# Row maxima placed by DMA, one pool of PSUM banks, and a new schedule in a vision tower on eight cores

### What does this kernel compute?

```python
tokens = patches @ W_map.T + b_map            # 196 x 768, then class token, positions
x = (tokens - mean) / sqrt(var + eps) * ln_w + ln_b        # over the whole image
att = softmax(q @ k.T / 4)                    # q, k, v: per head, 16 x 16 weights
h = concat(cls_tok, tokens + att @ v)
h = h + fixed_point_attention(layernorm(h))   # no softmax, rounded to 1/256 at each step
h = h + top2_of_8_experts(layernorm(h))
```

### Which lines change?

One DMA for each pair of heads and each head of it writes the 99 x 2 negated maxima as one row of the stacked q; the parts, transposes and copies go. For that the rows of an image are dealt to the two tiles alternately in the softmax stage (row 2r + t instead of 99t + r), so a partition's two maxima are neighbours in the row. The eight PSUM banks become one pool, of which a step takes one bank or an aligned pair. The first image's token product is made in two halves over the contraction, each as soon as its half of the patches is there. The plan has new durations, ranks and settings.

```diff
-MAX_HIGH, MAX_LOW = 32, 33
+MAX_ROW = 32
...
-    add("embed.ptok0", "PE", (1770, 1858), "load.low0 load.low1 setup.low_map0 setup.low_map1", "G", "embed.tok")
-    add("embed.ptok1", "PE", (1770, 1858), "embed.ptok0")
+    add("embed.ptok0", "PE", (1770, 1858), "load.low0 setup.low_map0 load.low1@1", "G", "embed.tok")
+    add("embed.ptok1", "PE", (1770, 1858), "load.low1 setup.low_map1 embed.ptok0")
...
-            add(f"soft.mx{p}", "DVE", (890, 982), f"soft.pmx{p} " + (f"soft.n2_{g - 2}" if g >= 2 else f"soft.n2_{g + 1}-1"))
-        either(f"soft.n1_{g}", {"DVE": (80, 187), "ACT": (114, 226)}, f"soft.mx{2 * g} soft.mx{2 * g + 1} "
-            + (f"soft.pnm{g - 2}" if g >= 2 else f"soft.pnm{g + 1}-1"))
-        add(f"soft.n2_{g}", "DVE", (88, 178), f"soft.n1_{g}")
-        add(f"soft.pnm{g}", "PE", (310, 550), f"soft.n2_{g}", "G", f"soft.nmb{g}")
-        either(f"soft.nma{g}", {"DVE": (480, 575), "ACT": (397, 502)}, f"soft.pnm{g}")
-        either(f"soft.nmb{g}", {"DVE": (490, 587), "ACT": (397, 502)}, f"soft.nma{g}")
+            add(f"soft.mx{p}", "DVE", (890, 982), f"soft.pmx{p} move.max{p}-{D_MAX}")
+            add(f"move.max{p}", "SP", (900, 3600), f"soft.mx{p}")
         for p in (2 * g, 2 * g + 1):
-            add(f"soft.psc{p}", "PE", (262, 444), f"soft.nmb{g}", "S", f"soft.p{p}")
+            add(f"soft.psc{p}", "PE", (262, 444), f"move.max{p}", "S", f"soft.p{p}")
...
-BANKS = {"G": 4, "S": 2}
+BANKS = 8
...
+                    emptied = [0.0 if h is None else end.get(steps[h][2], math.inf) for h in holders]
+                    if fills == "S":
+                        at, slot = min((max(emptied[b:b + 2]), b) for b in range(0, banks, 2))
+                    else:
+                        _, _, slot = min((max(at + self.WAKE[e], start), -emptied[b ^ 1], b) for b, at in enumerate(emptied))
+                        at = emptied[slot]
...
+            def maxima_to_rows(i, p):
+
+                sp.wait_ge(*done(f"soft.mx{p}", i))
+                for h in (0, 1):
+                    row = h * PART + MAX_ROW
+                    sp.dma_start(stA[row:row + 1, p // 2, 0, p % 2, :].bitcast(F32),
+                                 nm[:, i % D_MAX, p, h, :].bitcast(F32)).then_inc(maxima_moved[i % D_MAX][p], 16)
...
-                pe.wait_ge(*done(f"soft.nma{g}", i))
-                pe.wait_ge(*done(f"soft.nmb{g}", i))
+                pe.wait_ge(*maxima_placed(i, p))
                 s = vacant(f"soft.psc{p}", i)
                 for t in (0, 1):
                     for h in (0, 1):
                         rows = slice(h * PART, (h + 1) * PART)
-                        last = mm(s[0:T, h, t * ROWS:(t + 1) * ROWS], stA[rows, g, 1, pair, tile_rows(t)],
+                        last = mm(s[0:T, h, t * ROWS:(t + 1) * ROWS], stA[rows, g, 1, pair, soft_rows(t)],
                                   stA[rows, g, 0, pair, :], start=True, stop=True)
```

More of the change, by code:

```diff
@@ L1 @@
+import math
 from contextlib import ExitStack
@@ L43 @@
 UNIT = 2 * RT
-D_XT, D_TOK, D_STACK, D_V, D_H, D_H2, D_ROWS, D_XTC, D_ACC, D_HM, D_PARTS, D_HIGH, D_XP = 2, 3, 2, 2, 3, 2, 3, 2, 2, 2, 4, 2, 3
+D_XT, D_TOK, D_STACK, D_V, D_H, D_H2, D_ROWS, D_XTC, D_ACC, D_HM, D_PARTS, D_HIGH, D_XP, D_MAX = 2, 3, 2, 2, 3, 2, 3, 2, 2, 2, 4, 2, 3, 2
 def units_of(images):
@@ L87, in step_table @@
     for k in (0, 1):
-        add(f"load.x{k}", "SP", (600, 3800), f"load.high{k}-{D_XT} load.low{k}-{D_XT} setup.addends@1 setup.rest@2")
+        add(f"load.x{k}", "SP", (600, 3800), f"load.high{k}-{D_XT} load.low{k}-{D_XT} {'setup.x1@first' if k else ''} setup.addends@1 setup.rest@2")
         either(f"load.high{k}", {"ACT": (585, 690), "DVE": (680, 770)}, f"load.x{k} embed.ptok1-1")
         either(f"load.low{k}", {"POOL": (1320, 1360), "DVE": (690, 780)}, f"load.high{k}")
-    add("embed.ptok0", "PE", (1770, 1858), "load.low0 load.low1 setup.low_map0 setup.low_map1", "G", "embed.tok")
-    add("embed.ptok1", "PE", (1770, 1858), "embed.ptok0")
+    add("embed.ptok0", "PE", (1770, 1858), "load.low0 setup.low_map0 load.low1@1", "G", "embed.tok")
+    add("embed.ptok1", "PE", (1770, 1858), "load.low1 setup.low_map1 embed.ptok0")
     add("embed.tok", "DVE", (478, 575), f"embed.ptok1 setup.addend soft.H-{D_TOK}")
@@ L129, in step_table @@
         either(f"soft.z{g}", {"ACT": (232, 345), "DVE": (274, 365)}, f"soft.pz{g} soft.pzt-1")
-    add("soft.pzt", "PE", (950, 1180), "soft.z0 soft.z1 soft.z2 setup.wv", "S", "soft.hm")
+    add("soft.pzt", "PE", (1000, 1200), "soft.z0 soft.z1 soft.z2 setup.wv", "S", "soft.hm")
     add("soft.rden", "DVE", (225, 315), "soft.pzt")
@@ L139, in step_table @@
     add("qkv.rstd", "POOL", (675, 710), "qkv.var")
-    add("qkv.x2a", "DVE", (590, 680), "qkv.rstd qkv.pxT-1")
-    add("qkv.x2", "DVE", (275, 368), "qkv.x2a")
-    either("qkv.twice", {"ACT": (160, 280), "DVE": (120, 215)}, "qkv.x2")
+    add("qkv.x2a", "DVE", (580, 674), "qkv.rstd qkv.pxT-1")
+    add("qkv.x2", "DVE", (265, 361), "qkv.x2a")
+    either("qkv.twice", {"ACT": (200, 315), "DVE": (142, 237)}, "qkv.x2")
     add("qkv.pxT", "PE", (350, 573), "qkv.twice", "G", "qkv.xT")
@@ L179, in step_table @@
     add("route.rstd", "POOL", (665, 700), "route.var")
-    add("route.x3", "DVE", (590, 680), "route.rstd route.pxT-1")
-    either("route.twice", {"ACT": (160, 280), "DVE": (120, 215)}, "route.x3")
+    add("route.x3", "DVE", (580, 674), "route.rstd route.pxT-1")
+    either("route.twice", {"ACT": (200, 310), "DVE": (132, 227)}, "route.x3")
     add("route.pxT", "PE", (411, 670), "route.twice", "G", "route.xT")
@@ L211, in step_table @@
     for name, engine, took, after in (
-            ("W_map0", "DMA", (3900, 3900), ""), ("W_map1", "DMA", (3500, 3500), "setup.W_map0"), ("addends", "DMA", (5500, 5500), "setup.W_map1"),
-            ("Wa", "DMA", (1200, 1200), "setup.addends"), ("rest", "DMA", (8000, 8000), "setup.Wa"), ("W_e", "DMA", (9000, 9000), "load.x1--3"),
+            ("x1", "DMA", (0, 4900), ""),
+            ("W_map0", "DMA", (4700, 4700), ""), ("W_map1", "DMA", (4100, 4100), "setup.W_map0"), ("addends", "DMA", (3400, 3400), "setup.W_map1"),
+            ("Wa", "DMA", (2000, 2000), "setup.addends"), ("rest", "DMA", (7500, 7500), "setup.Wa"), ("W_e", "DMA", (9000, 9000), "load.x1--3"),
             ("addend", "DVE", (476, 569), "setup.addends"),
-            ("place", "POOL", (1800, 1850), "setup.addends"), ("low_rows", "DVE", (200, 283), "setup.addends"),
+            ("place", "POOL", (1650, 1700), "setup.addends"), ("low_rows", "DVE", (200, 283), "setup.addends"),
             ("b16", "ACT", (1050, 1175), "setup.rest"), ("wp16", "ACT", (580, 690), "setup.b16"), ("bp16", "ACT", (260, 373), "setup.wp16"),
@@ L225, in step_table @@
     once.append(("setup.wqk", {"ACT": (590, 695)}, None, None, ["setup.pwa"]))
-    once.append(("setup.place_v", {"POOL": (330, 360)}, None, None, ["setup.pwa"]))
-    once.append(("setup.pwv", {"PE": (350, 500)}, "G", "setup.wv", ["setup.place_v"]))
-    once.append(("setup.wv", {"ACT": (900, 1000)}, None, None, ["setup.pwv"]))
+    once.append(("setup.place_v", {"POOL": (180, 203)}, None, None, ["setup.pwa"]))
+    once.append(("setup.pwv", {"PE": (420, 565)}, "G", "setup.wv", ["setup.place_v"]))
+    once.append(("setup.wv", {"ACT": (780, 860)}, None, None, ["setup.pwv"]))
     for w, loaded, copied, rounded, taken, bias in (("b", "setup.b16 setup.bias", (574, 677), (370, 460), (670, 760), (1340, 1438)),
@@ L249 @@
 ODD_TILE = [f"experts.{step}{u}" for step in ("pe", "acc") for u in range(1, NE, 2)] + ["experts.logit1"]
-BANKS = {"G": 4, "S": 2}
-LATE_IN_PAIRS, LATE_UNITS = [f"experts.pe{u}" for u in (2, 3, 6, 7)], 3
+BANKS = 8
 class Plan:
     WAKE = {"PE": 50, "ACT": 25, "DVE": 25, "POOL": 67, "SP": 60, "DMA": 0}
+    BEGIN = {"POOL": 8450.0}
     FILLER, KEPT_FREE, FILLED = 170.0, 100.0, 1.0
[L263 to L293, removed]
@@ new lines @@
+    SWITCH, STAY, LEAN = 95.0, 0.0, {"DVE": 289.22}
+    STAGGER, WINDOW = 49911.69, 100.0
+    BACK = {"move": -277463.25, "setup": 689972.64, "load": 424928.46, "embed": -638.51, "soft": -157425.56, "qkv": -16365.16, "fixed": -112602.12,
+            "route": 290324.88, "experts": 579471.67}
+    EXTRA = {"move.qk": -14138.45, "move.heads": 518982.95, "move.rows": -56941.59, "qkv.hi": 1117568.05, "qkv.lo": -150798.99,
+             "setup.high0_e": -4106.9, "setup.middle_e": 210456.53, "setup.high1_e": 580850.98, "setup.low0_e": -773426.33, "setup.low1_e": 163124.76,
+             "setup.bias0_e": -294391.85, "setup.bias1_e": 237523.82, "load.x": 278326.4, "load.high": 218748.53, "load.low": -379176.82,
+             "embed.ptok": 566572.97, "embed.tok": 8088.74, "embed.psum": 245893.87, "embed.negmean": -145815.74, "embed.sq": -346637.22,
+             "embed.psq": -80911.24, "embed.var": -100276.54, "embed.rstd": 107072.81, "embed.xc": -170444.32, "embed.xw": -4764.27,
```

(145 more changed lines are left out.)

16 lines of the change are left out of this document (5 added, 11 removed).

### What does the profiler show before the change?

The page is one execution under the profiler, slowest core; times in us unless marked ns, Lnnn a source line. Parts: engine busy times, 40 slices in busy tenths (PEclk is TensorE's granted clock), DMA queues, the critical chain, the costliest instruction groups (busy, mean ns, idle before and its releaser), DMA issues.

```text
span 324.6 us, 8553 instructions; the slowest of 8 cores (316.6 to 324.6 us)
## 1 busy us (share of the span) xinstructions
PE 303.3 (93%) x3016; PEld 247.4 (76%) x3016; DVE 261.4 (81%) x665; ACT 195.7 (60%) x381; POOL 76.7 (24%) x126
## 2 busy tenths in 40 slices
PE   8898996999999989999899799999899899999995
PEld 8896864778878867787588587677677678789895
DVE  3449899459888896788899999888977669788897
ACT  2159678628588778788954875668786372640200
POOL 7532540004432050220401431112401003001210
PEclk9999859559999999999999999999999999999999
DMA  7938320000546223220330004303442244101000
GB/s 176 288 102 260 82 78 0 2 0 8 108 64 126 45 36 39 50 48 22 47 80 9 3 2 58 67 12 37 83 58 54 50 56 94 45 3 39 6 27 29
DMA packets 29028, 19.41 MB, mean 60 GB/s; under 512 B 21787, under 2 KB 25975, under 8 KB 28987
## 3 DMA queue, kind: packets, MB, share of 16 engines
q1 hardware_dynamic: 28987, 18.87, 28.2%
HBM read 13.99 MB, written 3.65 MB: 54 GB/s over the span
## 4 chain that ended last, share of the span: by engine, by line
PE 53%; DVE 17%; issue 12%; ACT 7%; DMA 6%; SPq 3%; POOL 1%; DVEq 0%; ACTq 0%; POOLq 0%
PE G L1216 9%; PE S L1116 4%; PE G L1042 3%; DVE acc L1703 3%; PE G L1246 3%; PE S L1205 3%; PE S L1194 3%; PE S L1237 3%; PE G L1279 3%; DVE nm L1512 3%; PE S L1171 2%; DMA XT<-x_dram 2%; PE G L1054 2%; DVE stA L1499 2%; PE G L1092 2%
## 5 line engine op out<-in xcount | busy, mean ns | idle before, releaser
L1512 DVE TENSOR_REDUCE nm<-S 99x4 f32<-99x788 f32 x48 | 45.9, 972 | 4.4 <-PE S L1171 4.2
L1305 ACT ACTIVATE S<-S 99x792 int16<-99x792 f32 x48 | 39.3, 831 | 12.6 <-PE S L1205 12.3
L1344 ACT ACTIVATE PA<-S 99x792 f32<-99x792 f32 x48 | 38.7, 830 | 6.8 <-PE S L1194 5.9
L1499 DVE SCALAR_TENSOR_TENSOR stA<-hiA,Wa,S 128x396 fp32r<-128x396 f32 x48 | 29.3, 621 | 6.1 <-ACT hiA L1305 5.5
L1703 DVE SCALAR_TENSOR_TENSOR acc<-G,gate,acc 128x192 f32<-128x192 f32 x71 | 29.0, 415 | 4.1 <-PE G L1096 2.4
L1279 PE MATMUL G<-ones 99*99 99x99 f32 x242 | 30.2, 281 | 1.1 <-POOL ones L1789 1.1
L660 DVE CAST SB<-S 99x792 f32<-99x792 int16 x41 | 24.4, 599 | 7.5 <-ACT S L1305 3.4
L1279 PEld LDWEIGHTS G<-ones 99*99 99x99 f32 x242 | 27.2, 192 | 3.3 <-POOL ones L1789 1.1
L1054 PE MATMUL G<-W_map_high,XT_high 128*99 128x192 f32 x96 | 26.3, 274 | 1.4 <-DVE XT_low L663 1.4
L1216 PE MATMUL G<-PA,xp 99*32 99x198 f32 x384 | 24.5, 372 | 0.9 <-DVE negmean L1468 0.6
L1055 PE MATMUL G<-W_map_low,XT_high 128*99 128x192 f32 x96 | 25.1, 261 | 0.0
(11 more groups left out here) (210 smaller groups left out, 767.5 us busy)
## 6 DMA issues: line engine op xcount, KB each, us to landing
stB<-heads_scratch SPq DMA_DIRECT2D x128, 37.1 KB, 2.1
XT<-x_dram SPq DMA_DIRECT2D x16, 294.0 KB, 3.6
heads_scratch<-parts SPq DMA_DIRECT2D x16, 148.5 KB, 6.0
SB<-w_e_dram SPq DMA_DIRECT2D x1, 1536.0 KB
out_dram<-acc SPq DMA_DIRECT2D x6, 192.0 KB, 2.0
PA<-wmap_dram SPq DMA_DIRECT2D x2, 288.0 KB, 4.6
PA<-w_b_dram SPq DMA_DIRECT2D x1, 576.0 KB
rows<-H SPq DMA_DIRECT2D x4, 74.2 KB
```

The costliest lines, as they stand in the source:

```text
L1305: return nc.scalar.activation(dst, src, ACT.Copy, scale=scale)
L1344: nc.scalar.activation(PA[0:T, (PAIRS * i + p) % D_PARTS].rearrange("p h c r -> p h (c r)"), bank(f"soft.psc{p}", i)[0:T, :, 0:2 * ROWS], ...
L1499: v.scalar_tensor_tensor(stA[:, g, s], hiA[:, (GROUPS * i + g) % D_HIGH, :, columns], low_rows[:, s:s + 1], bank(f"soft.pqk{g}", i)[:, :, ...
L1512: v.tensor_reduce(nm[:, (GROUPS * i + g) % 2, pair], scores[:, :, :, 1:], AX.X, ALU.max, negate=True)\
```

### What were the times without the change?

| what | value |
|---|---|
| time, median of 3 | 329.63 us |
| profiled execution: its own time | 326.39 us |
| profiled execution: span of the slowest core | 324.6 us |
| spans of the eight cores | 316.6 to 324.6 us |
| TensorE busy (fillers included) | 303.3 us, 93% |
| VectorE busy | 261.4 us, 81% |
| ScalarE busy | 195.7 us, 60% |
| GpSimd busy | 76.7 us, 24% |

### What did the forecast say?

TensorE was taken to bound the kernel, VectorE close behind. Savings of 9.9 us transposes, 1 us banks, 1 us start and 2 us shorter VectorE waits, given as 13.9 us, took 329.6 to 316 us, range 307 to 326.

### What happened to the run time?

Faster: a run takes 1.0% less time than it did.

The change makes the kernel 1.0% faster, which is within 2% but clear of the noise: the ratio to the kernel before is 0.990, 95% interval 0.9872 to 0.9927 (medians 327.37 us against 328.41 us, 21 executions each). Of the 328.4 us that is 3.3 us. The prediction was 316 us; the measured time lies outside its range. The ratio compares undisturbed executions, which leaves out 11 of the 21 after, the profiled one among them; the medians of all differ by 1.0 us only.

The account below looks back on a forecast made before the run.

Parts of the forecast that it names:

- what replaces them, 96 small transfers, loads neither engine: Maxima to scores: the 96 transfers replacing transposes, parts and copies load neither VectorE nor ScalarE; no cost was summed.
- the 2.1 us to landing: Maxima to scores: transfers of the heads land in 2.1 us today, so the new way grows little.
- the 2.3 us of the old way: Maxima to scores: four small operations and a group of transposes take some 2.3 us with their waits.
- The strongest rival: Transfer queue: maxima wait behind head loads, 2 to 3 us an image, about 20 us, 336 us; slower-than-2% chance 0.05.
- 9.9 us of transposes: TensorE: removing the 96 transposes of the maxima, 0.10 us each, saves 9.9 us at full clock.
- 2 us of shorter waits: TensorE's waits for VectorE shorten by 2 us as VectorE loses 14.3 us of parts and copies.
- The pool, the start and the new order: PSUM banks and kernel start: common pool gives the schedule room, 1 us; halved first product counted at 1 us.
- I let that stay as it is: Granted clock, at 0.66 to 0.83 between 30 and 80 us, was assumed unchanged; no term in the sum.

### Why was the prediction wrong?

The forecast was 316 us from 329.6 us, 13.9 us less; measured was a ratio of 0.990, 3.3 us of 328.4 us. The direction was right and the size was not.

**The main cause** is the issue time of the new transfers on the one queue that issues all transfers. Each of the 96 takes 0.76 us to issue, about 73 us in all, and the moves of the heads for the fixed-point attention stand behind them: from an image's first store to the last of its heads issued it took 11.9 us before and 20.4 us after, 10.9 us of it maxima. With the transfers left out (and the exponentials taken without the maxima) the kernel took 308.79 us (ratio 0.9419); issued from a constant, to a tile nobody reads, with no wait for the maxima before them and none of the scores behind them, they brought it back to 323.92 us (0.990). The transfers cost 15.8 us.

**The step that failed: "what replaces them, 96 small transfers, loads neither engine".** True, and the wrong question. The sum had no term for the queue. The prediction took the 2.1 us to landing as the transfer's price, and compared it with the 2.3 us of the old way; but sending the transfers aside, so that the scores no longer waited for them, changed nothing (ratio 0.9898). The term could have been read ahead of time from the change itself: the step table books `move.max`, the two transfers of a pair, with 900 ns of the queue, 43 us for 48 pairs. The two issues took 1.52 us, so by an estimate (0.62 us for each of 48 pairs) the plan, which fixes the order by that table, is some 30 us of queue time short. What the right figure in the table would bring was not tried.

**The strongest rival named the queue, and one half of the collision.** It had the maxima waiting behind the loads of the heads, 2 to 3 us an image and some 20 us in all, which gave 336 us. That happens: the chain that ended last on core 5 runs at one place through issues of maxima (L933), then of eight heads (L961), then of maxima again, their landing, and the scores (L1168):

```profile
104.19 0.76 SPq L933
...
104.99 0.56 SPq L961
...
108.41 0.43 SPq L961
...
108.88 0.78 SPq L933
...
109.70 2.53 DMA stA<-nm
...
112.27 0.44 PE P L1168 x4
```

But the heads wait behind the maxima as well, and that half is enough by itself: with scores that waited for no transfer the time stayed (ratio 0.9898), and TensorE's wait for the heads grew from 4.9 to 8.3 us (core 5). That 15.8 us came near the rival's 20 us is chance, as it counted one half only. Letting the queue wait for the maxima and move nothing cost under 1 us against no transfers (309.01 us), so it is the issues that fill the queue, not its waits.

**The removed work: 9.9 us of transposes and 2 us of shorter waits, 11.9 us forecast.** (Eight transposes in 0.82 us make 9.8 us for 96, a slip of 0.1 us.) Left out of the old kernel with everything else as it was, the parts, transposes and copies brought 5.1 us (322.51 us, ratio 0.9844, interval 2.9 to 7.4 us). TensorE was busy 303.8 us with them and 295.5 us without (core 5), 8.3 us less, but that core's span fell by 3.3 us only, from 323.6 to 320.3 us: TensorE stood the more. A likely reason, not tried, is that the old order had placed each engine's next step for the time that the work took.

**The pool, the start and the new order: 2 us forecast.** Without the way of the maxima on either side, the new kernel was 14.0 us faster than the old one (308.79 us against 322.51 us, some 2.6 us either way). The prediction read no large wait for banks and concluded that freedom in the order was worth 1 us; it had no term for the new ranks. That waits which end on VectorE or ScalarE in one order are absent in another is a reading that fits. How the 14.0 us divide between order, pool, halved first product and dealt rows was not tried.

So 5.1 + 14.0 - 15.8 = 3.3 us, where the forecast had 11.9 + 2 - 0 = 13.9. The three are steps from one measured kernel to the next, so they must add up; taken in another order of steps they could divide otherwise. The forecast was too high for the removed work, too low for the new order, and had nothing for the queue; that the first two partly cancel is luck.

**The clock was left as it was: "I let that stay as it is".** It did not stay. On core 5 the granted clock rose from 0.73 to 0.96 between 30 and 80 us and fell from 1.00 to 0.88 between 80 and 160 us; over its whole span it was 0.952 both times. So over the whole span it cost little against the kernel before. Against the kernel with no transfers it cost more. One stretch of the kernel after, core 5, by 4 us:

```profile
96.00:100.00 4.00, 2.97 (x34) 2.09 (x33) 4.00 (x6) 2.92 (x6) 0.00 (x0) 1.00 0.17 39
100.00:104.00 4.00, 2.70 (x34) 2.32 (x36) 2.26 (x7) 2.99 (x5) 0.69 (x1) 1.00 0.21 45
104.00:108.00 4.00, 4.00 (x54) 3.22 (x47) 3.24 (x6) 2.25 (x5) 0.24 (x1) 1.00 0.23 37
108.00:112.00 4.00, 3.06 (x46) 1.92 (x44) 3.96 (x10) 3.65 (x8) 1.72 (x2) 1.00 0.27 47
112.00:116.00 4.00, 3.73 (x35) 2.78 (x36) 2.57 (x5) 2.89 (x6) 1.42 (x2) 0.66 0.27 47
116.00:120.00 4.00, 4.00 (x27) 3.70 (x28) 0.83 (x2) 2.16 (x3) 0.00 (x0) 0.50 0.14 30
```

TensorE is busy 12.73 us of 16 while the queue issues maxima, and then runs at the lower of its two levels, 1.2 GHz (0.50 of full speed), from 116 to 120 us. The Trainium skill, "TensorE: Matmul & The Clock Gate", section "What's actually happening", says that "the default state is throttled, and activity releases the throttle"; the rows agree in direction, the clock here falling after the gaps. With no transfers TensorE is busy 13.79 us of the same 16, and the clock stays at 1.00 in this stretch:

```profile
112.00:116.00 4.00, 4.00 (x64) 3.29 (x62) 1.74 (x4) 3.27 (x5) 0.00 (x0) 1.00 0.00 0
116.00:120.00 4.00, 4.00 (x38) 3.75 (x37) 3.17 (x8) 2.12 (x5) 0.00 (x0) 1.00 0.16 40
```

Part of the 15.8 us is this: over the executions compared the mean core spans 318.5 us at clock 0.961 after, and 305.0 us at 0.981 without transfers. Cores at equal clock (0.976 to 0.979) span 312.8 us after (6 cores) and 306.0 us without (12 cores), so, as an estimate, of 13.5 us some 6.8 are lost at equal clock and the other 6.7 come with the clock. That gaps cause the falls is read from when they come and from the kernel after with two matmuls put ahead of each pair's scores, whose mean clock was 0.990; it was not tried apart from the work that moves with it.

The Trainium skill, "DMA: Bandwidth & Descriptors", section "Issuing engines are not separate DMA queues", says that starting transfers from several engines only saves sequencer time, "which is usually small relative to the DMA itself". Here it is 0.76 us each, against 2.53 us from the end of an issue to its landing in the chain above, and through what stands behind it in the queue it is the main cause; the measurement decides. "Perfetto Trace Analysis", section "What "DMA-bound" means", also of the Trainium skill, counts a sequencer track that is solid DMA slices among the bounds. The queue is that between 96.06 and 116.42 us of the kernel after: 19.7 us of the 20.4 us are issues and the short gaps between them.

### What carries over to other kernels?

A transfer that replaces compute has three prices: its landing, its bytes, and its issue, paid by everything behind it in the same queue. Count issues times issue time, look at the queue's timeline for what would stand behind them on the way to the bounding engine, and price a new schedule apart from the work that it drops. When gaps open in TensorE's work, look at the granted clock behind them: here about half of the transfers' price came with a lower clock.

### What was unexpected in the hardware?

- A transfer of 792 bytes in 99 pieces of 8 took 0.76 us to issue, longer than one of 37.1 KB of the heads (median 0.43 us), while the heads' landing did not grow beside it (2.1 us with these transfers, 2.3 us without).
- More work for TensorE raised its clock. 96 matmuls added to the kernel after took the mean granted clock from 0.961 to 0.990 and cost 3.7 us of time. At equal clock (0.976 to 0.979) the cores spanned 325.5 us with them and 312.8 us without, 12.7 us apart, though these are 2 cores against 6.
